# Gate opening, router and token placing of a graph layer with experts, reordered on one core

### Which function is being tuned?

```python
def rgcn(x, src, dst, edge_type, weight, root, bias):      # 8 relations, 21250 edges, D = 1024
    out = x @ root + bias
    for r in range(8):                                     # mean over the incoming edges of relation r
        ...
        out = out + mean @ weight[r]
    return out
xn = layernorm(x)
u = rgcn(xn, ...)
z = concat([u, xn], 1) @ w_gate + b_gate
x = x + tanh(u) * z + xn * (1 - z)                         # x1
h = layernorm(x)                                           # h: XN2 in the kernel
scores = softmax(h @ gate_w.T)                             # 8 experts
top_scores, sel = top_k(scores, 2)
# tokens sorted by expert; E = 8, H = 256
y = (silu(h @ w1[e]) * (h @ w3[e])) @ w2[e]
x = x + scatter_add(y * score)
```

### What does the change do?

- Gate opening: the stored x-part of tile 0 goes to a place of its own (`zg_first`) and is fetched some tiles earlier; the bias is loaded earlier; `seed(0)` runs ahead of the last accumulation; four instead of two staged parts of `w_gate` are asked for at once.
- Last gate tile: the logits of tile 8 and the turn of the first half of tile 9 go between the matmuls of its second half. The choice of experts runs in three pieces (tiles 0 to 6, 7 and 8, 9) and goes by the logits without the row's scale; the softmax comes after the placing.
- Placing: the counts by expert come from sums of the one-hots that TensorE adds up in two banks; positions are rounded by adding a large constant; the one-hots are bf16, and token numbers are placed as lane and tile.
- The block's end between gate and experts is gone. The first expert's weights are loaded while the last gate tile runs; ScalarE makes their high parts, GpSimd the low part of the first half of `w1` and `w3`, VectorE the other low parts.
- The first tile's hidden product runs in an order of its own, and the scores are placed before it.

```diff
+                        if g == 3 and j == 4:
+                            fetch_first_z()
                         if g == 3 and j == NT - 2:
 ...
-                            sp.wait_ge(g_used, ET - (ET - GR) % GR)
+                            sp.wait_ge(g_used, last_use(4))
+                            sp.dma_start(bgate_b[:], b_gate.partition_broadcast(P)).then_inc(rows_in, 16)
+                            sp.wait_ge(g_used, last_use(5))
                             fetch_u(0)
 ...
-                            load4(2)
-                            load4(3)
+                            for n in (2, 3, 4, 5):
+                                load4(n)
 ...
                     sp.dma_start(XN2[d * P:(d + 1) * P, :], xn2[:, d % 2]).then_inc(xn2_out[d % 2], 16)
+                    if d == NT - 2:
+                        sp.wait_ge(seeded, NT)
+                        sp.wait_ge(th_done, NT)
+                        sp.wait_ge(tu_done, 2 * NT)
+                        sp.wait_ge(gwt_done, 1)
+                        sp.wait_ge(once, GATE_W_SUMS)
+                        load_w13(0)
+                load_w2(0)
 ...
+                def high_w13(c):
+                    at = slice(4 * c, 4 * c + 4)
+                    act.wait_ge(raw13_in, 32)
+                    act.wait_ge(z_done, 2 * NT)
+                    a.activation(w13hi[:, 0, at], raw13[:, at], ACT.Copy).then_inc(w13_hi, 1)
+
+                xt_part(LATE, (0,))
+                xt_part(LATE, (1,))
+                high_w13(0)
+                x_norm2(LATE)
+                act.wait_ge(rt_hot, 1)
+                a.activation(place_tok[:, :, 0], tile_hot[:], ACT.Copy, scale=lane_row[:, 0:1]).then_inc(rt_hot, 1)
+                high_w13(1)
+                act.wait_ge(raw2_in, 16)
+                a.activation(w2hi[:, 0], raw2[:], ACT.Copy).then_inc(w2_hi, 1)
                 act.wait_ge(rt_lg, 1)
-                nc.scalar.activation(pr[:, 0:EARLY], lg[:, 0:EARLY], ACT.Exp).then_inc(rt_exp, 1)
-                xt_part(NT - 1)
-                x_norm2(NT - 1)
+                a.activation(ex[:], ex[:], ACT.Exp).then_inc(rt_exp, 1)
 ...
+                    if n == ET // GROUP - 1:
+                        seed(0)
                     accumulate(n)
 ...
+                    if j == NT - 4:
+                        route_constants()
+                    if j == NT - 2:
+                        choose_early()
+
+                finish_half(LATE, 0)
+                choose_late()
+                finish_half(LATE, 1)
+                step1(mean_and_var(LATE))
+                inv_std_first(LATE)
+                dve.wait_ge(lg_done, NT)
+                step1(v.scalar_tensor_tensor(lgx[:, LATE, 0:X], gw_neg[:], mv2[:, LATE, 0:1], logits_at(LATE),
+                                             ALU.mult, ALU.add))
+                top_two(v, step1, LATE, NT).then_inc(rt_oh, 1)
+                dve.wait_ge(rt_oh, 2)
+                step1(place_in_lane(v, step1, LATE, NT))
+                step1(v.tensor_scalar(pos_in[:, C2 - 2:C2], pos_in[:, C2 - 2:C2], past[:, 1:2], None, ALU.add))
+                inv_std_last(LATE)
+                step = step1
+
+                dve.wait_ge(rt_tot, 1)
+                step(v.tensor_scalar(ends_m[:], psum[2][:, 0:X], P / 2 - 0.5, MAGIC, ALU.add, ALU.add))
+                step(v.tensor_tensor_scan(starts[:, 1:X + 1], ends_m[:], magic[:], 0.0, ALU.add, ALU.subtract))
+                dve.wait_ge(rt_tot, 2)
+                step(v.tensor_tensor(from_at[:], psum[3][:, 0:X], starts[:, 0:X], ALU.add))
+                step(v.tensor_tensor(wit2[:], oh_e[:], from_at[:].unsqueeze(1).to_broadcast([P, C2, X]), ALU.mult))
+                step(v.tensor_reduce(pos_add[:], wit2[:], AX.X, ALU.add))
+                step(v.tensor_tensor(pos[:], pos_in[:], pos_add[:], ALU.add))
+                step(v.tensor_scalar(pos_m[:], pos[:], -(P / 2 - 0.5), MAGIC, ALU.add, ALU.add))
+                step(v.tensor_scalar(p_hi[:], pos_m[:], MAGIC, None, ALU.subtract))
+                v.tensor_tensor(tile_hot[:], te[:, 0, :].unsqueeze(1).to_broadcast([P, C2, MTE]),
+                                p_hi[:].unsqueeze(2).to_broadcast([P, C2, MTE]), ALU.is_equal).then_inc(rt_hot, 1)
+                step(v.scalar_tensor_tensor(p_nlo[:], pos_m[:], MAGIC, pos[:], ALU.subtract, ALU.subtract))
+                dve.wait_ge(rt_hot, 1)
+                v.tensor_tensor(place_tok[:, :, 1], tile_hot[:], tile_row[:], ALU.mult)
+                for c in range(C2):
+                    ins = v.tensor_scalar(poh[:, c], neg_iota[:], p_nlo[:, c:c + 1], None, ALU.is_equal)
+                    if c % PC == PC - 1:
+                        ins.then_inc(rt_poh, 1)
+                dve.wait_ge(rt_placed, 1)
+                step(v.tensor_scalar(tok_l[:], psum[7][:, 0:MTE], 1.0, -1.0, ALU.max, ALU.add))
+                v.scalar_tensor_tensor(tok_i[:], psum[7][:, MTE:2 * MTE], float(P), tok_l[:], ALU.mult,
+                                       ALU.add).then_inc(rt_idx, 1)
 ...
+                split_scores()
+                split_w13(0, 1)
+                spare_rows()
+                split_w2(0)
+                some_spare()
+                scores()
 ...
+                pool.wait_ge(w13_hi, 1)
+                nc.gpsimd.tensor_tensor(w13lo[:, 0, 0:4], raw13[:, 0:4], w13hi[:, 0, 0:4].bitcast(F32),
+                                        ALU.subtract).then_inc(w13_ready[0], 1)
+                for i in range(2):
+                    pool.wait_ge(x1_out[i], 16 * NT // 2)
+                    pool.wait_ge(xn2_out[i], 16 * NT // 2)
+                pool.wait_ge(rt_idx, 1)
 ...
+                    if j == LATE:
+                        gate(j, 1, range(0, 4))
+                        logits(j - 1)
+                        gate(j, 1, range(4, 6))
+                        turn_x1(j, (0,))
+                        gate(j, 1, range(6, KC))
 ...
-                turn_x(0)
-                pe.wait_ge(minus_ready, 1)
-                less_hi_x(0)
-                turn_x(1)
                 pe.wait_ge(rt_ready, 1)
                 expert = expert_of(0)
-                hidden(0, 0, expert)
-                less_hi_x(1)
-                hidden(0, 1, expert)
+                turn_x(0)
                 place_scores()
+                pe.wait_ge(minus_ready, 1)
+                first_hidden(expert)
+                find_spare()
```

More of the change, by code:

```diff
@@ L690, in _ @@
                         load3(g + 2, 1)
-                for n in (4, 5):
+                for n in (6, 7):
                     load4(n)
+                fetch_x(0)
+                sp.wait_ge(y_out3[1], 16 * (3 * NT // 2 + 1))
+                fetch_z(1)
+                fetch_x(1)
                 for i in range(2):
                     sp.wait_ge(y_out3[i], 16 * 2 * NT)
[L695 to L702, removed]
                 for j in range(NT + 1):
@@ L929, in x_parts, with xt_part @@
                                          scale=rstd_1[:, j:j + 1]).then_inc(xn_done, 1)
-                def xt_part(j):
-                    for g in range(2):
+                def xt_part(j, halves=(0, 1)):
+                    if j == 0:
+                        for i in range(2):
+                            act.wait_ge(y_out3[i], 16 * 2 * NT)
+                    for g in halves:
                         act.wait_ge(tx_done, 2 * j + g + 1)
@@ new lines, in hi_x, with lo_x @@
+                def hi_x(i):
+                    s = i % 2
+                    if i >= 2:
+                        act.wait_ge(hidden_done, i)
+                    for g in range(2):
+                        act.wait_ge(xt_done, 2 * i + g + 1)
+                        a.activation(xthi[:, s, g * BANK:(g + 1) * BANK], psum[2 + g][:], ACT.Copy).then_inc(xt_hi, 1)
+                def lo_x(i):
+                    s = i % 2
+                    for g in range(2):
+                        act.wait_ge(xt_left, 2 * i + g + 1)
+                        a.activation(xtlo[:, s, g * BANK:(g + 1) * BANK], psum[2 + g][:], ACT.Copy).then_inc(xt_lo, 1)
@@ new lines, in hi_g, with lo_g, evacuate @@
+                def hi_g(i):
+                    s = i % 2
+                    act.wait_ge(gt_done, i + 1)
+                    if i >= 2:
+                        act.wait_ge(out_done, i)
+                    a.activation(gthi[:, s], psum[4][:, 0:H], ACT.Copy).then_inc(gt_hi, 1)
+                def lo_g(i):
+                    s = i % 2
+                    act.wait_ge(gt_left, i + 1)
+                    a.activation(gtlo[:, s], psum[4][:, 0:H], ACT.Copy).then_inc(gt_lo, 1)
+                def evacuate(i):
+                    s = i % 2
+                    for c in range(2):
+                        if c == 0:
+                            act.wait_ge(ye_done, i + 1)
+                        else:
+                            act.wait_ge(out_done, i + 2)
+                        if i >= 2:
+                            act.wait_ge(ye_out[s], 16 * (i // 2))
+                        if i == 0 and c == 0:
```

(167 more changed lines are left out.)

635 lines of the change are left out of this document (269 added, 366 removed).

### What does the profiler show before the change?

One profiled execution on the slowest core, in us unless ns is written; L12 is line 12 of the kernel. 1 busy time (PEld: TensorE's weight loads), 2 busy tenths in 40 slices (PEclk: granted clock), 3 DMA queues, 4 the chain that ended last, 5 costly groups with the idle time before them and its releaser, 6 DMA issues. The chain is left out here.

```text
span 1738.4 us, 21736 instructions
## 1 busy us (share of the span) xinstructions
PE 1659.6 (95%) x7670; PEld 1359.9 (78%) x7670; DVE 1031.1 (59%) x1512; ACT 649.9 (37%) x935; POOL 776.2 (45%) x674
## 2 busy tenths in 40 slices
PE   7999999999999999999999999999799968999997
PEld 5888888888888888888777878878578857777886
DVE  8574655566333342424599999999867676334300
ACT  2311111132222213121366666656554413444553
POOL 1002434586655656565556665655200004545543
PEclk9999999999999999999999999999899978999999
DMA  6229999624444353434789888888844437786654
GB/s 215 91 83 339 309 311 290 205 67 137 144 123 157 109 164 110 151 128 130 280 303 316 282 297 294 285 310 280 284 159 175 143 130 230 194 227 164 180 108 61
DMA packets 181752, 346.26 MB, mean 199 GB/s; under 512 B 25602, under 2 KB 82994, under 8 KB 181648
## 3 DMA queue, kind: packets, MB, share of 16 engines
q1 hardware_dynamic: 91648, 176.38, 30.0%
q0 software_dynamic: 46336, 126.51, 24.9%
q10 hardware_dynamic: 43664, 41.99, 7.5%
HBM read 243.69 MB, written 101.12 MB: 198 GB/s over the span
## 5 line engine op out<-in xcount | busy, mean ns | idle before, releaser
L1517 POOL DMA_INDIRECT gathered<-Y,edges x184 | 233.2, 1267 | 165.3 <-PE banks L1672 136.1
L1482 POOL DMA_INDIRECT SORTED<-edges,place_at x167 | 200.9, 1203 | 186.1 <-DMA SORTED<-edges,place_at 141.9
L878 ACT ACTIVATE ghi<-gathered,edge_w 128x1024 fp32r<-128x1024 f32 x184 | 210.9, 1151 | 138.4 <-DMA gathered<-Y,edges 83.8
L1273 DVE SCALAR_TENSOR_TENSOR glo<-gathered,edge_w,ghi 128x1024 fp32r<-128x1024 f32 x184 | 235.1, 1278 | 25.6 <-ACT ghi L878 25.5
L1493 POOL DMA_INDIRECT edge_w<-INV,edges x184 | 179.6, 976 | 127.1 <-DMA edge_w<-INV,edges 102.0
L1534 PE MATMUL banks<-whi,xhi 128*128 128x512 f32 x480 | 190.6, 397 | 0.6 <-DVE xlo L1112 0.6
L1536 PE MATMUL banks<-whi,xlo 128*128 128x512 f32 x480 | 187.3, 390 | 0.0
L1535 PE MATMUL banks<-wlo,xhi 128*128 128x512 f32 x480 | 187.1, 390 | 0.0
L823 ACT ACTIVATE ring_hi<-raw_chunk 128x512 fp32r<-128x512 f32 x140 | 83.2, 625 | 256.4 <-PE banks L1634 184.0
L1671 PE MATMUL banks<-ghi,sel 128*128 128x512 f32 x368 | 145.1, 394 | 12.6 <-DVE glo L1273 12.5
L1630 PE MATMUL banks<-ring_hi,xhi 128*128 128x512 f32 x400 | 155.7, 389 | 0.0
(11 more groups left out here) (342 smaller groups left out, 3482.3 us busy)
## 6 DMA issues: line engine op xcount, KB each, us to landing
raw<-in_L_ffn_w SPq DMA_DIRECT2D x24, 1024.0 KB, 9.7
t_set<-in_L_gnn_weight ACTq DMA_DIRECT2D x80, 256.0 KB, 6.2
TW<-t_set ACTq DMA_DIRECT2D x80, 256.0 KB, 4.4
raw_chunk<-TW SPq DMA_DIRECT2D x80, 256.0 KB, 2.8
Y<-y_out SPq DMA_DIRECT2D x60, 256.0 KB, 4.2
raw_chunk<-in_L_gnn_weight SPq DMA_DIRECT2D x60, 256.0 KB, 3.0
Y<-half_v SPq DMA_DIRECT2D x50, 256.0 KB, 2.4
w_stage<-in_L_gnn_weight SPq DMA_DIRECT2D x22, 512.0 KB, 5.7
```

The source lines that it names most:

```text
L878: nc.scalar.activation(ghi[:, t % HR], gath[t % GR][:], ACT.Copy, scale=edge_w[:, t:t + 1]).then_inc(g_hi, 1)
L1273: v.scalar_tensor_tensor(glo[t % GR][:], gath[t % GR][:], edge_w[:, t:t + 1], ghi[:, t % HR].bitcast(F32), ALU.mult, ALU.subtract).then_in ...
L1482: nc.gpsimd.indirect_dma_start(out=SORTED, out_offset=bass.IndirectOffsetOnAxis(ap=place_at[:, c:c + 1], axis=0), in_=entry[:, c], in_offs ...
L1517: nc.gpsimd.indirect_dma_start(out=gath[t % GR][:], out_offset=None, in_=Y, in_offset=bass.IndirectOffsetOnAxis(ap=edges[:, t, 0:1], axis= ...
```

### How long did it take before?

| what | value |
|---|---|
| time, median of 3 | 1735.82 us (1735.78 to 1738.44) |
| profiled execution, its own time | 1740.14 us |
| its span in the trace | 1738.4 us |
| TensorE busy with matmuls | 1659.6 us (95%) |
| VectorE, ScalarE, GpSimd busy | 1031.1, 649.9, 776.2 us |
| mean granted TensorE clock | 0.982 of full speed |

### What was expected?

TensorE was taken to set the time. Opening 6.5 us, clock 1 and router 13.5, less 2.5 for work moved into the gate, made 18.5 us less: 1717.3 us, predicted as 1717, range 1709 to 1727.

### What happened to the run time?

The edit saved 0.6% of the run time.

| what | before | after |
|---|---|---|
| time, median of 6 runs each | 1736.88 us | 1726.85 us (1722.78 to 1730.01) |
| ratio | | 0.994, interval 0.9925 to 0.9955 |
| profiled execution, its own time | 1740.14 us | 1727.63 us |
| its span | 1738.4 us | 1725.8 us |
| matmuls busy, share of the span | 95% | 96% |

The kernel is 10.0 us faster; 18.5 less had been forecast (1717.3, range 1709 to 1727). The time is inside that range by 0.15 us only.

The account below looks back on a forecast made before the run.

Parts of the forecast that it names:

- TensorE sets the time, so holes that close reach the end: Whole kernel: TensorE is full before, inside and after the gate, so gains at the opening and router should reach the end.
- The opening, 6.5 us plus 1 us of clock: Gate opening: first gate matmul at about 1248.5 instead of 1255.0, 6.5 us earlier; less half clock gives perhaps 1 us more.
- The weights did not bind, as assumed: Gate opening: the weights were said to follow in time by their own arrivals once the matmul starts earlier.
- The 2.5 us of logits and turns moved into the gate stage: Gate: logits and turns moved ahead into it were counted as a 2.5 us loss against the gains.
- The token index after about 17 us: Router: index ready about 17 us after the gate instead of 27.1, counting remaining small VectorE operations at 0.2 us each.
- its way to slower: Router: GpSimd's subtraction stretches to three times 6.4 us, small VectorE operations double, gathers start over 20 us later; 1742 us.
- GpSimd's low part at 6.4 us, scaled from 0.80 us for 256 elements: Router: GpSimd's subtraction of 2048 elements takes 6.4 us and should end before the index is there.
- The gather 4.6 us as before: Behind the token index: the gather costs 4.6 us, unchanged.
- From the first to the third turn 12.5 us, partly because a wait for split weights goes: Start of the expert stage: 15.9 us, partly waiting for split weights, becomes 12.5 us with those split ahead.
- Nothing lost behind the third turn: Expert stage after the third tile's turn: the sum has no loss there; gains at the holes should reach the end.
- 13.5: Last gate matmul to the third tile's turn: 47.7 us becomes about 34, a gain of 13.5 us.

### Why was the prediction right in direction and too large in size?

The main cause of the 10 us: two holes of TensorE got shorter. The chain of operations between the last gate matmul and the first gathers is 8.1 us shorter (27.12 to 19.05 us), and the gate opens 5.9 us sooner (12.84 to 6.97). The first two tiles behind the gathers take 4.2 us less (15.92 to 11.73), by less time at half clock and a shorter placing of the scores. 6.2 us of all that are given back in the expert stage (284.16 to 290.32 us), behind the turn of its third tile (the transposition on TensorE that opens a tile).

In the chain most is won ahead of the choice of experts: from the last gate matmul to VectorE's operation on the last tile's logits it took 11.3 us before (1406.56 to 1417.82, the 4.2 us of idle VectorE in it) and 4.1 after (1399.65 to 1403.75); from there to the index 15.9 and 15.0, with GpSimd's hindrance in the latter. These are stages of one pair of traces: a part was put back in a run for the opening, and taken out for GpSimd's work in the chain; the other edits were not tried one by one.

- **TensorE sets the time, so holes that close reach the end.** Right for the opening: with the old opening put back into the changed kernel the stage took 14.42 us and the time rose from 1726.85 to 1732.79 us (that stage was 1.6 us longer than in the kernel before). Not right as a rule for the whole: the expert stage, taken to run as before, took 6.2 us more.
- **The opening, 6.5 us plus 1 us of clock.** The first gate matmul came 6.7 us sooner (1255.01 to 1248.33 us), 0.8 of which the trace had gained before the opening. Half clock behind it lasted 3.2 us instead of 4.4, and the twelfth gate matmul, at full clock in both, came 7.3 us sooner (1259.84 to 1252.50 us): 0.7 us more, where 1 was forecast. Even that is not shown to be the change's: in the five other kernels with the new opening this half clock lasted 3.2 to 5.3 us. The weights did not bind, as assumed.
- **The 2.5 us of logits and turns moved into the gate stage did not lengthen it.** The sum took them off the gain, and this term did not come: the stage took 151.55 us before and 151.32 after. TensorE's matmuls there grew by 1.5 us (147.14 to 148.64), and its idle time fell by 1.7 (4.41 to 2.68).
- **The token index after about 17 us: it took 19.05.** The chain itself was shorter than thought, but GpSimd's low part, 4.49 us, held a VectorE operation on 128x2 elements for 4.42 us. This was counted as free because it should end before the index is there; it did end before, yet the index depends on VectorE. With that work given to VectorE behind the scores, the same operation took 0.23 us and the index came after 14.85 us: 4.2 us less. The time was then 1721.68 us. The prediction had this hindrance only as its way to slower, with both engines stretched; here VectorE alone paid, once. The Trainium skill's page "SBUF — State Buffer", section "Who interferes with whom", says that a VectorE operation in a two-port mode, which tensor_scalar can enter, and a GpSimd operation exclude each other, and that the one issued second is blocked fully until the first is done; the trace agrees with the blocking, 4.42 us for the tensor_scalar that began 0.10 us behind the 4.49.
- **GpSimd's low part at 6.4 us, scaled from 0.80 us for 256 elements.** It took 4.49 us for 2048: eight times the elements took 5.6 times the time, so scaling by size was too much. The 0.80 was a mean in which some products were stretched beside VectorE's splits; undisturbed ones took 0.72 to 0.74 us, and by these the factor is 6.1 to 6.2. The Trainium skill's page "GPSIMD Engine Reference", section 3.1, has 4497 ns for an fp32 addition of 2048 elements, and the trace agrees.
- **The gather 4.6 us as before.** From the index to the first turn it took 5.05 us, 0.4 more.
- **From the first to the third turn 12.5 us, partly because a wait for split weights goes.** It took 11.73, but that reason was wrong: TensorE had no such wait there before. Its matmuls filled 15.88 of 15.92 us, and the hidden product began at 1443.7 us right behind the second tile's turn, when `w1` and `w3` were split (1443.5). What changed was the clock and the work. TensorE ran at half clock for 9.2 us of that stage before and for 5.4 after (mean granted clock 0.71 and 0.77); 3.8 us less at half speed are worth about 1.9 us. And the 20 matmuls that place the scores took 1.4 us at half clock where they had taken 2.3 at full. That 12.5 came near is luck.
- **Nothing lost behind the third turn.** This step failed. Up to there the trace is 18.8 us ahead, 18.0 by the change, against a forecast of 18.5 for the end. That these two agree is in part luck: from the last gate matmul to the third turn 11.9 us were won and not 13.5, and the 2.5 us counted for the moved work were not lost. The end is 12.6 ahead in the same pair of traces, and 10.0 by the medians, since the execution profiled before was 3.3 us over its median and the one after 0.8. Six steps from the third turn on take 69.99 us instead of 65.11, 4.9 of the 6.2. One of them takes 14.1 us: the first scatter lands late, GpSimd's gate products for the fourth tile start late, and just then VectorE splits the third expert's weights, so the products take 1.98 and 1.58 us instead of 0.73. TensorE waits 2.0 us and runs eight matmuls at 1.2 GHz, 0.43 us apart and not 0.23, which costs about 1.7 us more. A split of that size had cost the kernel before a step of 11.48 us, so the stall itself is worth about 2.6. With the split held until those products are done, the scatter as late as before, the step took 10.0 us, the next, now beside the split, 11.4, and the stage 285.7. With the products put ahead of the waiting scatter and the split left, they were still stretched (2.67 and 1.59 us), that step took 12.4 us and the next 17.9.

What the 6.2 us hold besides that stall is only partly known. In the whole stage TensorE's idle time grew by 4.2 us, of which 3.8 is longer waiting for GpSimd's products (9.6 us instead of 5.8), and its matmuls by 2.0. Two steps at the start are longer by 0.8 and 1.3 us; TensorE waits 1.6 us for the first tile's products in the former, and 1.2 us for the second tile's, beside the second expert's split, in the latter. The plain steps take 10.01 to 10.05 us where they took 9.97 to 10.01, about 0.04 us each; why was not tried. How much of the 4.6 us comes back in an average execution stays open too: the timed gain was 3.8 us by the medians with overlapping intervals, and holding the loads instead, which cleared the same step in the trace, took 1725.57 us, not measurably less than the change.

### What carries over to other kernels?

GpSimd was not a free helper while VectorE walked a chain of small dependent operations: here one GpSimd operation of 4.49 us made that chain 4.2 us longer, and the profile books it as busy time of a tiny operation. Put such work where VectorE is not the one awaited, or give it to VectorE off the chain. When a stage starts sooner, look at what then meets in the next one, queue by queue: here a scatter, three loads and a split that had been apart came together.

### What did the runs show of the hardware that was not expected?

- A gather's issue on GpSimd took 0.95 us alone and 1.5 to 3.3 us beside VectorE's weight split, a scatter's 1.6 us alone and 1.8 to 3.5 us. The first scatter's issue took 3.40 us in six of the seven traces after the change; where the scores came sooner it met no split and took 1.63.
- The first scatter took 12.7 us from issue to landing beside 3 MB of loads, 8.0 us with the loads held, and 10.1 us in the kernel before.
- Executions of one kernel vary by 7 us (1722.8 to 1730.0 us after the change), and the first 1241 us alone by 3 us in the traces of kernels that are the same up to there, so a gain of 3 to 4 us is read more surely from a stage of the trace than from a median of five.
